# Conditional adapter on one core: the order of batch 0's up products, and where SyncE reads its expert numbers

## The chip, the core and the metric

The kernel runs on one core of a Trainium2 chip. The metric is the device time of one execution in microseconds (us); lower is better. Three runs of the kernel before gave 66.93, 67.00 and 68.86 us, median 67.0.

## The reference

Four batches of 512 tokens with 512 features each; every batch b picks one of three experts, `stream[b]`, and all matrices and vectors come from that expert.

```
Wd, bd = W_down[stream], b_down[stream]     # 512 x 256
Wu, bu = W_up[stream], b_up[stream]         # 256 x 512
h = einsum('bsh,bhk->bsk', x, Wd) + bd
h = gelu(h)                                  # exact
h = einsum('bsk,bkh->bsh', h, Wu) + bu
h = x + h
out = layernorm(h) * ln_w[stream] + ln_b[stream]   # over the 512 features, float32
```

## The kernel before, in words

**Precision.** Each float32 operand of a matmul is split into a high part (rounded to fp32r) and a low part (the rest). A product is then three matmuls: high x high, high x low of the second operand, low x high. So x becomes `x_hi`, `x_lo`, the down weights `wd_hi`, `wd_lo`, the up weights `wu_hi`, `wu_lo`, and the gelu output `hid_hi`, `hid_lo`. Buffers of these have two slots, chosen by b % 2. The raw `x_raw` and `w_raw` have one slot per batch.

**Engines.** ScalarE (ACT) makes most high parts (`hi_x`, `hi_wd`, `hi_wu`), runs gelu twice for each half j of the hidden features (once into `hid_hi`, once in place into PSUM), and copies the rows of x into `y_ps` as the residual (`copy_rows`). GpSimd (POOL) makes the low parts of the weights and of most of x (`lo_wu` L279, `lo_wd` L274, `lo_x` L268) and the power of -0.5 for the layernorm (`inverse_std`, L284). VectorE (DVE) makes `hid_lo` (L434; in halves L440), and does the layernorm of each tile t of 128 tokens in `y_ps`: statistics (L445), moments (L449), `var_eps` (L453, for two tiles at once), centring (L462), and the result (L472). TensorE (PE) does the products. SyncE (SP) issues most transfers.

**Order.** Every engine has its own program, written out by hand, and waits on semaphores; an engine never passes a waiting instruction. PE, for each of batches 0 to 2: the down stage (`down`, 12 matmuls for each of j = 0, 1), then the up stage: for each of four tiles t and both j, `up` issues hid_hi x wu_hi (L645), hid_hi x wu_lo (L647), for j=0 the bias product (L653), and `up_low` the product of hid_lo (L665). The last low product of a tile signals `y_done`, and DVE's statistics wait for it. The first `up` of each j waits for `hid_hi`, `wu_hi` and `wu_lo` of that j. From batch 1 on the first product of a tile waits for `copied`, which ACT signals after DVE's result of the same tile of the batch before (`norm_done`). Batch 3 is done in halves of 256 tokens.

POOL after `lo_wu` of batch 0: for batch 1 `lo_x`, `lo_wd`, `lo_x`, `lo_wd` (two of its four x parts are made by DVE), then `inverse_std` of batch 0's tiles 0 and 1, of tiles 2 and 3, then `lo_wu(1, 0)`, `lo_wu(1, 1)`, four `lo_x` and two `lo_wd` of batch 2, and so on for each batch. `inverse_std` waits for DVE's `var_eps`.

DVE in batch 0: statistics and moments of tiles 0 and 1, their var_eps, centring of both, the same up to var_eps for tiles 2 and 3, results of tiles 0 and 1, `hid_lo` of batch 1's j=0, centring of tiles 2 and 3, result of tile 2, `hid_lo` of j=1, result of tile 3.

SP reads batch 0's expert number from DRAM, issues its weights (L223, L224, L198) and batch 1's x (L192), then reads the other three numbers from DRAM (L228), then issues batch 1's weights (L195, L198), the layernorm rows, batch 2's x and the rest. ACT has loaded the same numbers into the SBUF tile `index` at the start (L377, semaphore `index_in`), for DVE, which builds the selection of bias rows from them.

Of the kernel before, what the change touches and what calls it, by code (L numbers as in the profile page):

```python
# [13 lines left out]
DMA = 16  # L14
# [3 lines left out]
def conditional_adapter_kernel(  # L18
# [7 lines left out]
    out: bass.AP,  # L26
):
    B, _, _, HALF, S = x_cols.shape
    KT = 2 * HALF
    H = KT * P  # L30
    BN = (weights.shape[2] - BIAS_PAD) // (2 * KT * P) * P
    JT = BN // P
    TT = S // P
# [15 lines left out]
    with ExitStack() as ctx:  # L49
        def sb(name, shape, dt=F32):  # L50
            return ctx.enter_context(nc.sbuf_tensor(name, shape, dt, align_bytes=64))

        def sem(name):
            return ctx.enter_context(nc.semaphore(name))
# [13 lines left out]
        index = sb("index", [P, B], expert_of_batch.dtype)  # L68
# [43 lines left out]
        index_in = sem("index_in")  # L112
# [61 lines left out]
        def rows_of(b):  # L174
            return x_raw[:, b - 1, :, :].rearrange("q k s -> q (k s)").rearrange("q (t h) -> q t h", h=H)
# [7 lines left out]
        @block.sync  # L183
        def _(sp):
            expert = [sp.value_load(expert_of_batch[0:1, 0:1], min_val=0, max_val=weights.shape[0] - 1)]

            def row_of(b):
                return weights[bass.ds(expert[b], 1), :, :].rearrange("e q n -> (e q) n")

            def load_x(b, c):  # L190
                ks = slice(HALF * c, HALF * (c + 1))
                sp.dma_start(x_raw[:, b, ks, :], x_cols[b, c]).then_inc(x_in[b][c], DMA)  # L192

            def load_wd(b):
                sp.dma_start(w_raw[:, b, 0:WD_END], row_of(b)[:, 0:WD_END]).then_inc(wd_in[b], DMA)  # L195

            def load_wu(b):
                sp.dma_start(w_raw[:, b, WU0:WROW], row_of(b)[:, WU0:WROW]).then_inc(wu_in[b], DMA)  # L198

            def load_ln(b):  # L200
                sp.dma_start(ln_gb[:, b, :, :].rearrange("q a h -> q (a h)"),
                             ln_rows[bass.ds(expert[b], 1), :].to_broadcast([P, 2 * H])).then_inc(ln_in[b], DMA)

            def load_rows(b):
                if b == 1:

                    sp.wait_ge(early_x_lo_done, KT)
                    sp.wait_ge(hid_ps_done, 1)
                else:

                    sp.wait_ge(x_lo_done, KT * (b - 1) - HALF)
                    if b == 2:
                        sp.wait_ge(early_x_lo_done, EARLY)
                sp.dma_start(rows_of(b), x_rows[b]).then_inc(rows_in[b], DMA)

            def store(b):
                for c in range(2):
                    ts = slice(2 * c, 2 * c + 2)
                    sp.wait_ge(norm_done, TT * b + 2 * c + 2)
                    sp.dma_start(out_rows[b, :, ts, :], result[:, b % 2, ts, :]).then_inc(stored[b][c], DMA)  # L220


            sp.dma_start(w_raw[:, 0, 0:HALF * BN], row_of(0)[:, 0:HALF * BN]).then_inc(first_wd_in[0], DMA)  # L223
            sp.dma_start(w_raw[:, 0, HALF * BN:WD_END], row_of(0)[:, HALF * BN:WD_END]).then_inc(first_wd_in[1], DMA)  # L224
            load_wu(0)
            load_x(1, 0)
            load_x(1, 1)
            _, others = nc.values_load_multi_w_load_instructions(  # L228
                expert_of_batch[0:1, 1:B], engines=(mybir.EngineType.SP,), min_val=0, max_val=weights.shape[0] - 1)
            expert.extend(others)  # L230
            load_wd(1)
            load_wu(1)
            load_ln(0)
            load_x(2, 0)
            load_x(2, 1)
            load_rows(1)
            load_wd(2)
            load_wu(2)
            load_ln(1)
            load_x(3, 0)  # L240
            load_x(3, 1)
            load_rows(2)
            load_wd(3)
            load_wu(3)
            load_ln(2)
            load_ln(3)
            store(0)
            load_rows(LAST)
            for b in range(1, LAST):
                store(b)  # L250
            for t in range(TT):
                if t == SHARED_T:
                    sp.wait_ge(shifted, 1)
                else:
                    sp.wait_ge(last_norm_done, LAST_ON_DVE.index(t) + 1)
                sp.dma_start(out_rows[LAST, :, t, :], result[:, LAST % 2, t, :]).then_inc(stored_last[t], DMA)

            for b in range(LAST):
                for c in range(2):
                    sp.wait_ge(stored[b][c], DMA)  # L260
            for t in range(TT):
                sp.wait_ge(stored_last[t], DMA)
# [287 lines left out]
        def _(pe):  # L550
# [38 lines left out]
            def down(b, j, first):  # L589
                p = b % 2  # L590
                cols = slice(j * P, (j + 1) * P)
                for k in range(KT):
                    if first:
                        wd_hi_ready(b)
                        x_hi_ready(b, k)
                    nc.tensor.matmul(hid_ps[:, p, j, :], wd_hi[:, p, k, cols], x_hi[:, p, k, :],  # L596
                                     start=(k == 0), stop=False)
                    if first:
                        x_lo_ready(b, k)
                    nc.tensor.matmul(hid_ps[:, p, j, :], wd_hi[:, p, k, cols], x_lo[:, p, k, :],  # L600
                                     start=False, stop=False)
                    if first:
                        wd_lo_ready(b, k)
                    last = nc.tensor.matmul(hid_ps[:, p, j, :], wd_lo[:, p, k, cols], x_hi[:, p, k, :],  # L604
                                            start=False, stop=(k == KT - 1))
                last.then_inc(hid_ps_done, 1)
# [25 lines left out]
            def up(b, t, j, low=True):  # L632
                p = b % 2
                rows = slice(t * P, (t + 1) * P)
                n = JT * b + j + 1
                if b and j == 0:

                    pe.wait_ge(copied, TT * (b - 1) + t + 1)
                if b == LAST and t >= 2:
                    n += JT  # L640
                if t == 0 or (t == 2 and b == LAST):
                    pe.wait_ge(hid_hi_done, n)
                    pe.wait_ge(wu_hi_done, b + 1)
                    pe.wait_ge(wu_lo_done, JT * b + j + 1)
                nc.tensor.matmul(y_ps[:, t, :], hid_hi[:, p, j, rows], wu_hi[:, p, j, :],  # L645
                                 start=False, stop=False, skip_group_check=True)
                nc.tensor.matmul(y_ps[:, t, :], hid_hi[:, p, j, rows], wu_lo[:, p, j, :],  # L647
                                 start=False, stop=False, skip_group_check=True)
                if j == 0:
                    if (b, t) == (0, 0):  # L650
                        pe.wait_ge(pick_done, B)
                        pe.wait_ge(bias_parts_done, 1)
                    nc.tensor.matmul(y_ps[:, t, :], pick[:, b, :], bias_parts[:],  # L653
                                     start=False, stop=False, skip_group_check=True)
                if low:
                    up_low(b, t, j)

            def up_low(b, t, j):
                p = b % 2
                n = JT * b + j + 1  # L660
                if b == LAST and t >= 2:
                    n += JT
                if t == 0 or (t == 2 and b == LAST):
                    pe.wait_ge(hid_lo_done, n)
                last = nc.tensor.matmul(y_ps[:, t, :], hid_lo[:, p, j, t * P:(t + 1) * P], wu_hi[:, p, j, :],  # L665
                                        start=False, stop=(j == JT - 1), skip_group_check=True)
                if j == JT - 1:
                    last.then_inc(y_done, 1)
# [7 lines left out]
            for b in range(LAST):  # L676
                if b == 0:
                    down_whole(0)
                else:
                    down(b, 0, True)  # L680
                down(b, 1, b == 0)
                up(b, 0, 0)
                up(b, 1, 0)
                up(b, 0, 1, low=False)
                up(b, 1, 1, low=False)
                up_low(b, 0, 1)
                up_low(b, 1, 1)
                for t in range(2, TT):
                    for j in range(JT):
                        up(b, t, j)  # L690
# [43 lines left out]
```

## Time and profile before

| | |
|---|---|
| median of three runs | 67.0 us |
| the profiled execution's own time | 66.88 us |
| its span, first to last instruction | 65.2 us |
| mean granted TensorE clock | 0.961 of full speed |
| busy: PE, DVE, POOL, ACT | 54.7, 52.1, 41.6, 32.4 us |
| bytes moved | 17.92 MB |

Times below are from the start of the span. In a timeline row the first number is the start, the second the busy time, `xN` the number of instructions merged, and the brackets at the end tell how long the engine idled before it and what released it. Ends of matmuls are modelled, so the distance between starts says more of PE's pace than the busy time does. SPq and ACTq rows are the issuing of a transfer; its data lands later.

### The profile page before, as it was taken

What the parts mean: (1) busy time and instruction counts of PE and PEld (TensorE: products, weight loads), DVE (VectorE), ACT (ScalarE), POOL (GpSimd) and SP (SyncE); (2) the same over time, 40 slices, a digit from 0 to 9 for tenths busy, and PEclk for the clock granted to TensorE, in tenths of its full rate; (3) what the DMA queues carried; (4) which work ended last, traced back from release to release, by engine and by line L of the source; (5) the groups of instructions that cost most, each with busy time, mean ns of one, the idle gap of its engine ahead of it and who ended that gap; (6) DMA issues with size and microseconds to landing.
All of it is one profiled execution on the core that took longest, in us unless ns stands there. A gap on an engine that the chain in (4) does not pass through costs nothing. (4 is left out here: it accounts for less than half of the span.)

```text
span 65.2 us, 914 instructions
## 1 busy us (share of the span) xinstructions
PE 54.7 (84%) x254; PEld 43.8 (67%) x254; DVE 52.1 (80%) x103; ACT 32.4 (50%) x51; POOL 41.6 (64%) x50
## 2 busy tenths in 40 slices
PE   0999899939999999999999999999997999960000
PEld 0979446818888888878888888788995797830000
DVE  0049999658999996979998597999999999999900
ACT  0160306998821539999800999940469038040000
POOL 5600070197999569999999999999389111346300
PEclk9999999999999999999999999999999999999555
DMA  0898989279999999999999999996005234400850
GB/s 0 236 405 251 303 272 372 103 180 396 289 345 435 425 412 418 415 407 438 395 412 402 415 415 427 432 405 274 25 0 239 83 146 176 161 0 0 308 177 8
DMA packets 5058, 17.92 MB, mean 275 GB/s; under 512 B 694, under 2 KB 694, under 8 KB 4668
## 3 DMA queue, kind: packets, MB, share of 16 engines
q1 hardware_dynamic: 4608, 16.80, 66.9%
q10 hardware_dynamic: 444, 1.06, 4.7%
q14 instruction: 4, 0.03, 0.3%
q8 instruction: 2, 0.03, 0.2%
HBM read 13.66 MB, written 4.19 MB: 274 GB/s over the span
## 5 line engine op out<-in xcount | busy, mean ns | idle before, releaser
L645 PE MATMUL y_ps<-wu_hi,hid_hi 128*128 128x512 f32 x32 | 12.8, 401 | 1.4 <-ACT hid_hi L362 1.0
L268 POOL TENSOR_TENSOR x_lo<-x_raw,x_hi 128x512 fp32r<-128x512 f32 x10 | 12.9, 1313 | 0.4 <-ACT x_hi L342 0.4
L647 PE MATMUL y_ps<-wu_lo,hid_hi 128*128 128x512 f32 x32 | 12.5, 390 | 0.0
L284 POOL TENSOR_TENSOR rstd<-var_eps,minus_half 128x2 f32<-128x2 f32 (+1 forms) x10 | 6.4, 642 | 9.5 <-DVE var_eps L453 9.5
L279 POOL TENSOR_TENSOR wu_lo<-w_raw,wu_hi 128x512 fp32r<-128x512 f32 x8 | 10.5, 1334 | 3.0 <-ACT wu_hi L352 3.0
L665 PE MATMUL y_ps<-wu_hi,hid_lo 128*128 128x512 f32 x32 | 12.0, 391 | 0.0
L462 DVE SCALAR_TENSOR_TENSOR y_ps<-y_ps,mean_var,ln_gb 128x512 f32<-128x512 f32 x16 | 11.4, 748 | 0.0
L472 DVE SCALAR_TENSOR_TENSOR result<-y_ps,rstd,ln_gb 128x512 f32<-128x512 f32 x15 | 10.9, 746 | 0.4 <-POOL rstd L284 0.2
L445 DVE BATCH_NORM_STATS2 stats<-y_ps 128x6 f32<-128x512 f32 x16 | 10.5, 684 | 0.0
L645 PEld LDWEIGHTS y_ps<-wu_hi,hid_hi 128*128 128x128 f32 x32 | 6.0, 188 | 3.8 <-ACT hid_hi L362 1.4
L274 POOL TENSOR_TENSOR wd_lo<-w_raw,wd_hi 128x512 fp32r<-128x512 f32 x6 | 8.3, 1388 | 0.0
L596 PE MATMUL hid_ps<-x_hi,wd_hi 128*128 128x512 f32 x20 | 8.2, 410 | 0.0
L604 PE MATMUL hid_ps<-x_hi,wd_lo 128*128 128x512 f32 x20 | 7.8, 390 | 0.0
L600 PE MATMUL hid_ps<-x_lo,wd_hi 128*128 128x512 f32 x20 | 7.8, 389 | 0.0
L357 ACT ACTIVATE y_ps<-x_raw 128x512 f32<-128x512 f32 x12 | 7.0, 604 | 0.0
L665 PEld LDWEIGHTS y_ps<-wu_hi,hid_lo 128*128 128x128 f32 x32 | 5.9, 188 | 1.5 <-DVE hid_lo L434 0.3
L434 DVE TENSOR_TENSOR hid_lo<-hid_ps,hid_hi 128x512 fp32r<-128x512 f32 x6 | 4.2, 692 | 3.3 <-ACT hid_ps L364 3.3
L647 PEld LDWEIGHTS y_ps<-wu_lo,hid_hi 128*128 128x128 f32 x32 | 6.0, 188 | 1.1
L362 ACT ACTIVATE hid_hi<-hid_ps,w_raw 128x512 fp32r<-128x512 f32 x6 | 4.1, 682 | 5.3 <-PE hid_ps L604 5.3
L342 ACT ACTIVATE x_hi<-x_raw 128x1024 fp32r<-128x1024 f32 x5 | 5.3, 1061 | 2.6 <-DMA x_raw<-x_cols 2.6
L426 DVE CAST x_hi<-x_raw 128x512 fp32r<-128x512 f32 x6 | 2.5, 422 | 4.7 <-DMA x_raw<-x_cols 4.7
L653 PE MATMUL y_ps<-bias_parts,pick 128*128 128x512 f32 x16 | 6.3, 394 | 0.0
(51 smaller groups left out, 91.8 us busy)
## 6 DMA issues: line engine op xcount, KB each, us to landing
x_raw<-x_cols SPq DMA_DIRECT2D x6, 512.0 KB, 7.8
x_raw<-x_rows SPq DMA_DIRECT2D x3, 1024.0 KB, 11.4
out<-result SPq DMA_DIRECT2D x6, 512.0 KB, 7.4
w_raw<-weights SPq DMA_DIRECT2D x4, 512.0 KB, 8.7
ln_gb<-ln_rows SPq DMA_DIRECT2D x4, 512.0 KB, 14.2
w_raw<-weights SPq DMA_DIRECT2D x3, 516.0 KB, 10.6
x_raw<-x_cols ACTq DMA_DIRECT2D x2, 512.0 KB, 3.8
out<-result SPq DMA_DIRECT2D x4, 256.0 KB, 2.5
```

The costliest lines, as they stand in the source:

```text
L268: nc.gpsimd.tensor_tensor(x_lo[:, b % 2, k, :], x_raw[:, b, k, :], x_hi[:, b % 2, k, :].bitcast(F32), ALU.subtract).then_inc(x_lo_done, 1)
L274: nc.gpsimd.tensor_tensor(wd_lo[:, p, k0:k1, :], raw_wd(b, k0, k1), wd_hi[:, p, k0:k1, :].bitcast(F32), ALU.subtract).then_inc(wd_lo_done, 1)
L279: nc.gpsimd.tensor_tensor(wu_lo[:, b % 2, j, :], raw_wu(b, j, j + 1)[:, 0, :], wu_hi[:, b % 2, j, :].bitcast(F32), ALU.subtract).then_inc( ...
L445: nc.vector.bn_stats(stats[:, b % 2, t, :], y_ps[:, t, :]).then_inc(stats_done, 1)
L462: nc.vector.scalar_tensor_tensor(out=y_ps[:, t, :], in0=y_ps[:, t, :], scalar=mean_var[:, p, t, 0:1], in1=ln_gb[:, b, 0, :], op0=ALU.subtract,
L472: nc.vector.scalar_tensor_tensor(out=result[:, p, t, :], in0=y_ps[:, t, :], scalar=rstd[:, p, t:t + 1], in1=ln_gb[:, b, 1, :], op0=ALU.mul ...
L596: nc.tensor.matmul(hid_ps[:, p, j, :], wd_hi[:, p, k, cols], x_hi[:, p, k, :], start=(k == 0), stop=False)
L600: nc.tensor.matmul(hid_ps[:, p, j, :], wd_hi[:, p, k, cols], x_lo[:, p, k, :], start=False, stop=False)
L604: last = nc.tensor.matmul(hid_ps[:, p, j, :], wd_lo[:, p, k, cols], x_hi[:, p, k, :], start=False, stop=(k == KT - 1))
L645: nc.tensor.matmul(y_ps[:, t, :], hid_hi[:, p, j, rows], wu_hi[:, p, j, :], start=False, stop=False, skip_group_check=True)
L647: nc.tensor.matmul(y_ps[:, t, :], hid_hi[:, p, j, rows], wu_lo[:, p, j, :], start=False, stop=False, skip_group_check=True)
L665: last = nc.tensor.matmul(y_ps[:, t, :], hid_lo[:, p, j, t * P:(t + 1) * P], wu_hi[:, p, j, :], start=False, stop=(j == JT - 1), skip_grou ...
```

## The change

Two edits.

1. PE, batch 0's up stage. Before, tiles 0 and 1 go first, with the low products of j=0 in place and those of j=1 after both, then tiles 2 and 3 one after the other. Now all 20 products without `hid_lo` are issued first, tile by tile with j=0 and j=1, and then the eight products with `hid_lo`. Batches 1 to 3 keep their order.
2. SP reads the expert numbers of batches 1 to 3 from the tile `index` in SBUF, one load for each, after a wait for `index_in`; before, it read them from DRAM in one block. The place in SP's order is the same.

```
@@ SP
             load_x(1, 0)
             load_x(1, 1)
-            _, others = nc.values_load_multi_w_load_instructions(
-                expert_of_batch[0:1, 1:B], engines=(mybir.EngineType.SP,), min_val=0, max_val=weights.shape[0] - 1)
-            expert.extend(others)
+
+            sp.wait_ge(index_in, DMA)
+            for b in range(1, B):
+                expert.append(sp.value_load(index[0:1, b:b + 1], min_val=0, max_val=weights.shape[0] - 1))
             load_wd(1)
             load_wu(1)
@@ PE
                 down(b, 1, b == 0)
+                if b == 0:
+                    for t in range(TT):
+                        for j in range(JT):
+                            up(b, t, j, low=False)
+                    for t in range(TT):
+                        for j in range(JT):
+                            up_low(b, t, j)
+                    continue
                 up(b, 0, 0)
                 up(b, 1, 0)
```

PE before, the start of batch 0's up stage. L645 and L647 are the two products of hid_hi, L653 the bias, L665 the low product.

```order
L645 MATMUL y_ps<-wu_hi,hid_hi 128x512 [waits wu_lo_done,wu_hi_done,hid_hi_done]
L647 MATMUL y_ps<-wu_lo,hid_hi 128x512
L653 MATMUL y_ps<-bias_parts,pick 128x512 [waits bias_parts_done,pick_done]
L665 MATMUL y_ps<-wu_hi,hid_lo 128x512 [waits hid_lo_done]
L645 MATMUL y_ps<-wu_hi,hid_hi 128x512
L647 MATMUL y_ps<-wu_lo,hid_hi 128x512
L653 MATMUL y_ps<-bias_parts,pick 128x512
L665 MATMUL y_ps<-wu_hi,hid_lo 128x512
L645 MATMUL y_ps<-wu_hi,hid_hi 128x512 [waits wu_lo_done,wu_hi_done,hid_hi_done]
L647 MATMUL y_ps<-wu_lo,hid_hi 128x512
```

PE now, the same place; the lines of the program are one higher (L646 stands for L645, and so on).

```order
L646 MATMUL y_ps<-wu_hi,hid_hi 128x512 [waits wu_lo_done,wu_hi_done,hid_hi_done]
L648 MATMUL y_ps<-wu_lo,hid_hi 128x512
L654 MATMUL y_ps<-bias_parts,pick 128x512 [waits bias_parts_done,pick_done]
L646 MATMUL y_ps<-wu_hi,hid_hi 128x512 [waits wu_lo_done,wu_hi_done,hid_hi_done]
L648 MATMUL y_ps<-wu_lo,hid_hi 128x512
```

The wait for the second half of wu_lo (j=1) stood at the ninth matmul of the stage and stands at the fourth; the low products follow as one run of eight behind the twentieth matmul, so tile 0's last product is the 22nd instead of the 13th.

SP, between the issue of batch 1's x (L192) and of its weights (L195).

```order
 L192 DMA x_raw<-x_cols 128x1024 x2
-L228 TENSOR_LOAD expert_of_batch_ptr
-L228 REGISTER_ALU
-L228 TENSOR_LOAD expert_of_batch
-L228 ISA x6
+L231 TENSOR_LOAD index
+L231 ISA x2
+L231 TENSOR_LOAD index
+L231 ISA x2
+L231 TENSOR_LOAD index
+L231 ISA x2
 L195 ISA
```

Two loads from DRAM, of the pointer and of the numbers, became three loads from the SBUF tile; the ISA rows are the checks of the range.

## Rows read from the trace of the kernel before

**Rows 1.** The page: busy time of each engine, and POOL's busy tenths in 40 slices.

```profile
PE 54.7 (84%) x254; PEld 43.8 (67%) x254; DVE 52.1 (80%) x103; ACT 32.4 (50%) x51; POOL 41.6 (64%) x50
...
POOL 5600070197999569999999999999389111346300
```

**Rows 2.** The view of waits: us in total, times, longest.

```profile
POOL rstd L284 <- DVE var_eps L453: 9.5, 6, 2.8
```

**Rows 3.** Timeline of PE: batch 0's up, then the down and up stages that follow.

```profile
14.47 0.47 PE L645 MATMUL y_ps<-wu_hi,hid_hi 128*128 128x512 f32 x1 [1.00 <-ACT hid_hi L362]
14.78 0.40 PE L647 MATMUL y_ps<-wu_lo,hid_hi 128*128 128x512 f32 x1
...
17.33 0.62 PE L665 MATMUL y_ps<-wu_hi,hid_lo 128*128 128x512 f32 x2
...
20.97 0.39 PE L596 MATMUL hid_ps<-x_hi,wd_hi 128*128 128x512 f32 x1
...
26.41 0.39 PE L645 MATMUL y_ps<-wu_hi,hid_hi 128*128 128x512 f32 x1
...
34.62 0.39 PE L604 MATMUL hid_ps<-x_hi,wd_lo 128*128 128x512 f32 x1
...
45.64 0.38 PE L624 MATMUL hid_ps<-x_hi,wd_lo 128*128 128x256 f32 x1
```

**Rows 4.** Timeline of POOL; the second row is line L279's, ns min/median/max.

```profile
12.72 2.86 POOL L279 TENSOR_TENSOR wu_lo<-w_raw,wu_hi 128x512 fp32r<-128x512 f32 x2 [3.02 <-ACT wu_hi L352]
...
L279 POOL TENSOR_TENSOR wu_lo<-w_raw,wu_hi x8: 1288/1296/1612, 12.7 to 49.4; 128x512 fp32r<-128x512 f32 x8
...
23.39 0.70 POOL L284 TENSOR_TENSOR rstd<-var_eps,minus_half 128x2 f32<-128x2 f32 x1 [1.25 <-DVE var_eps L453]
24.06 1.30 POOL L279 TENSOR_TENSOR wu_lo<-w_raw,wu_hi 128x512 fp32r<-128x512 f32 x1
...
32.86 1.32 POOL L274 TENSOR_TENSOR wd_lo<-w_raw,wd_hi 128x512 fp32r<-128x512 f32 x1
...
44.26 1.32 POOL L274 TENSOR_TENSOR wd_lo<-w_raw,wd_hi 128x512 fp32r<-128x512 f32 x1
```

**Rows 5.** Timeline of DVE; the fifth row is line L453's, ns min/median/max.

```profile
17.75 1.30 DVE L445 BATCH_NORM_STATS2 stats<-y_ps 128x6 f32<-128x512 f32 x2
...
19.37 0.87 DVE L453 TENSOR_SCALAR var_eps<-mean_var 128x2 f32<-128x2 f32 x1
20.16 1.40 DVE L462 SCALAR_TENSOR_TENSOR y_ps<-y_ps,mean_var,ln_gb 128x512 f32<-128x512 f32 x2
...
23.08 0.17 DVE L453 TENSOR_SCALAR var_eps<-mean_var 128x2 f32<-128x2 f32 x1
...
L453 DVE TENSOR_SCALAR var_eps<-mean_var x10: 153/168/1314, 19.4 to 60.3; 128x2 f32<-128x2 f32 x6, 128x1 f32<-128x1 f32 x4
...
48.65 0.74 DVE L440 TENSOR_TENSOR hid_lo<-hid_ps,hid_hi 128x256 fp32r<-128x256 f32 x2
...
61.17 0.75 DVE L472 SCALAR_TENSOR_TENSOR result<-y_ps,rstd,ln_gb 128x512 f32<-128x512 f32 x1
```

**Rows 6.** Timeline of ACT: wd_hi of batch 1, first copies, gelu in batch 3.

```profile
16.06 1.06 ACT L346 ACTIVATE wd_hi<-w_raw 128x1024 fp32r<-128x1024 f32 x1 [0.17 <-DMA w_raw<-weights]
...
25.04 1.12 ACT L357 ACTIVATE y_ps<-x_raw 128x512 f32<-128x512 f32 x2
...
48.21 0.44 ACT L372 ACTIVATE hid_ps<-hid_ps,w_raw 128x256 f32<-128x256 f32 x1
```

**Rows 7.** SP's issues; the index's transfer, us to landing; GB/s in 40 slices.

```profile
5.11 0.91 SPq L192 DMA_DIRECT2D x_raw<-x_cols  x2
12.38 0.35 SPq L195 DMA_DIRECT2D w_raw<-weights  x1
...
index<-expert_of_batch ACTq DMA_DIRECT2D x1, 2.0 KB, 4.4
...
GB/s 0 236 405 251 303 272 372 103 180 396 289 345 435 425 412 418 415 407 438 395 412 402 415 415 427 432 405 274 25 0 239 83 146 176 161 0 0 308 177 8
```

## The prediction, made before the change was run

> **What bounds the kernel now.** I read the page first. TensorE (PE) is busy 84% of the span, VectorE (DVE) 80%, and GpSimd (POOL), busy only 64% overall, shows nines without a gap from slice 16 to slice 27 [rows 1]. So three engines are nearly full, and the question is which one hands its lateness to which. The view of waits answers part of it: POOL waits six times, 9.5 us in all, for DVE's var_eps [rows 2]. POOL works in program order, so everything behind such a wait moves with it.
>
> Then the timelines, one engine at a time. PE is fed without a gap: from 14.78 to 20.97 it makes 27 starts, 0.229 us apart [rows 3]. Where it waits, or nearly waits, it is for POOL. Its up stage of batch 0 starts at 14.47, 0.14 us after the first wu_lo is done (12.72 + 1.61 = 14.33; the longest product of that line is this one) [rows 3, 4]. In batch 2's down stage the second half of wd_lo is done at 32.86 + 1.32 = 34.18 and the matmul that wants it starts at 34.62: 0.44 us of slack. In batch 3 the same product is done at 44.26 + 1.32 = 45.58 and its matmul starts at 45.64: no slack [rows 3, 4]. Between 24.06 and 45.58 POOL never pauses. It is therefore nearly critical from 24.06 on, and what sets the 24.06 is DVE: POOL idles 1.25 us before 23.39, until the var_eps of batch 0's tiles 2 and 3 is there [rows 4]. Last, DVE: it is busy with few holes to its last result at 61.17, and only that result's store follows [rows 5].
>
> **PE order, the first stall.** All 28 matmuls of the stage stay. Before, a product of j=1 is first wanted as the ninth, at 14.78 + 7 x 0.23 = 16.40. Now it is the fourth, due at 15.25, and it waits for the second wu_lo, done at 12.72 + 2.86 = 15.58 [rows 4]. With the same 0.14 us behind it, it starts at 15.72. A matmul after a gap takes 0.31 us to the next start (14.47 to 14.78), each later one 0.229 [rows 3]. The down stage of batch 1 is 24 starts behind 16.03: 21.53, against 20.97. Term: +0.56 us on PE.
>
> **PE order, DVE gets its first tile later.** Before, tile 0 is finished by the low product that starts at 17.33, and DVE's first statistics start at 17.75 [rows 3, 5]. Now that product is the 17th start behind 16.03, so 19.93, and with some 0.4 us of its own it ends near 20.33. DVE starts at about 20.38, 2.63 us later; its order is fixed, and it has nothing else to do meanwhile. Before, its var_eps of tiles 0 and 1 starts 1.62 us behind the statistics (19.37) and takes 0.87 us, where its sister at 23.08 takes 0.17 [rows 5]. Now it would start at 22.00, when POOL has finished its products and stands idle, and take 0.17: 0.70 us is given back. The centring that stood at 20.16 starts at 22.11. The var_eps of tiles 2 and 3 is 2.92 us behind it (20.16 to 23.08): 25.03. POOL starts its power at 25.34 and wu_lo of batch 1 at 26.01, against 23.39 and 24.06 [rows 4]. Term: +1.95 us on POOL.
>
> The Trainium skill has a rule for the 0.70: by "SBUF — State Buffer", section "Who interferes with whom", VectorE in a two-port mode and GpSimd shut each other out for a whole instruction. By that rule the refund comes; were 0.87 us the cost of the operation itself, the POOL term would be 2.65. The trace agrees with the rule so far: L453 has a median of 0.168 and a longest of 1.314 us [rows 5].
>
> **How the lateness travels.** wu_lo of batch 1 is done at 26.01 + 1.30 = 27.31, PE starts the up stage at 27.45 instead of 26.41, and with 0.08 of the restart it is 1.12 late. ACT's copies into PSUM wait for DVE's results: 25.9 instead of 25.04 [rows 6], 0.9 late, so they stay inside PE's 1.12. wd_lo of batch 2 is done at 34.18 + 1.95 = 36.13 and its matmul is due at 34.62 + 1.12 = 35.74: PE is then 1.65 late. wd_lo of batch 3 is done at 45.58 + 1.95 = 47.53, and since nothing was spare there PE is 2.0 late. ACT's gelu of the next half ends at 48.21 + 0.44 + 2.0 = 50.65 [rows 6]. DVE's second small subtraction, at 48.98 before (the pair runs from 48.65 to 49.39, 0.41 each), starts near 50.7, 1.72 us late [rows 5]. From there DVE runs to the end. POOL and PE win some of theirs back in batch 3, where POOL waits for DVE anyway, but DVE sets the end. Sum: +0.56 and +1.95 do not add, they meet; what reaches the end is **+1.7 us** on the profiled execution's own 66.88 us (span 65.2 and 1.7 around it): 68.6. That execution is 0.12 under the median of the runs, 67.0; I leave the sum as it is.
>
> **SyncE's reads.** Removed is a block with two loads from DRAM and their checks; added are a wait for the index's transfer and three loads from SBUF. SP has issued its last x transfer at 5.11 + 0.91 = 6.02 and issues batch 1's weights at 12.38, 6.36 us later. The index's transfer is ACT's third issue, right at the start of the program, and lands 4.4 us after it [rows 7]; I allow it 2.2 us for its start, so it is there by 6.6 and the wait is 0.6 us at most. The load from SBUF is not in this trace. At the low end it costs nothing, and SP issues near 6.6; at the high end each costs half the old block, 3.18, and SP issues at 16.1. I take less than 1.9 each, which keeps the issue before 12.38, since the nearest small steps on SP are under 1 us and the old block ran while the queue was full. An early issue fills a hole: slices 7 and 8 moved 103 and 180 GB/s where about 400 is usual, 0.84 MB or 2.1 us of transfer [rows 7]. The x transfers ahead in the queue still land first. ACT waits 0.17 us for the weights at 16.06 [rows 6], but behind it POOL is busy with x_lo. I book 0; the cover is POOL's order, and without it 0.17 would come back.
>
> The Trainium skill, "Runtime: NRT & Kernel Launch", section "Instruction fetch mechanics", puts a register load at about 200 ns per register. The old block took far longer, so the trace does not agree; by that figure three SBUF loads are over before 8 us, and the sum stays at 68.6.
>
> **Rivals.** A. Only the first stall reaches the end: +0.56, 67.4. For it: PE and POOL both waited a little before, which can absorb. Against: POOL's nines [rows 1]. It decides if wu_lo of batch 1 slips less than 0.6 us (PE's own 0.56 and the 0.06 spare at 45.64). B, the other side. The hole in the queue was what held the chain, and filling it moves everything of batch 1 and 2 up by its 2.1 us: 68.6 - 2.1 = 66.5, not slower. For it: the hole, and ACT's 0.17 at 16.06. Against: no later wait of PE or POOL is for a transfer. It decides if batch 1's weights gate POOL's first wd_lo. C. Slow loads: from 1.9 us each the weights come late, and at 3.18 everything behind them slips 3.7. The rows that ACT copies at 25.04 then come near 28.5, and PE, late by over 2 us there, is over 3 late once the gelu queued behind the copies is through: 70.2. D. DVE loses all its blocked var_eps, also the longest one, whose 1.31 us are 1.14 too many [rows 5]: 68.6 - 1.1 = 67.5. Against it: DVE waits for ACT at 50.65 anyway, which takes the refund.
>
> **How the numbers follow.** Forecast 0.72, A 0.10, B 0.05, C 0.06, D 0.07. The forecast's own range is 68.0 to 69.2, give or take one blocked var_eps; some 0.22 of its 0.72 lies under 68.34, the line of 2% (about what a measurement of this kernel tells from no change) over 67.0. Slower: 0.50 + 0.06 and a little of D's and A's tails, 0.58. Within 2%: 0.22 + 0.10 + 0.04 + 0.06 less those tails, 0.39. Faster: 0.03, the best of B. The range 67.3 to 69.4 takes in A and D.
>
> **What would show it.** A PE gap near 15.3 to 15.7; first statistics of DVE near 20.4; POOL's wu_lo of batch 1 near 26.0; the down stages of batches 2 and 3 waiting for wd_lo; batch 1's weights issued before 12.38 with POOL no earlier for it; DVE's last result starting near 62.9. I am wrong if wu_lo of batch 1 starts before 25, or if PE enters batch 3's down stage less than 1 us late.

## The result, and the profile after

The changed kernel takes **68.46 us** (median of 9 runs, 68.17 to 68.80); the kernel before, run beside it, 66.86 us (10 runs). The ratio is 1.024, with a 95% interval of 1.022 to 1.026: slower. The profiled execution took 68.84 us (span 67.1), 1.96 us above that of before. A few executions of any kernel here come out slower as a whole (for instance 68.86 us of the kernel before, 69.13 of e3 and 69.92 of e4 below): the medians count them, the ratios and the spreads named below leave them out.

The page of the changed kernel: busy time of each engine, POOL's and the transfers' 40 slices.

```profile
PE 56.4 (84%) x254; PEld 44.9 (67%) x254; DVE 51.6 (77%) x103; ACT 32.4 (48%) x51; POOL 41.7 (62%) x50
...
POOL 5500070296999507999999999999997003237300
...
GB/s 0 283 351 279 218 290 391 412 420 395 432 427 402 418 408 417 420 399 419 405 415 425 378 403 247 34 268 54 0 10 312 0 56 256 156 0 0 272 198 9
```

The counts of instructions are the same for all five, and DVE and POOL are busy as long as before, within 0.5 us [rows 1]. PE shows 1.7 us more for the same 254 matmuls; 0.9 of it lies ahead of the first up product (12.03 us of PE work between 2 us and that product, 11.13 before), and a matmul behind a gap is a little longer (0.47 for 0.39 us). The loss is in waits. The view of waits of the changed kernel (us in total, times, longest):

```profile
POOL rstd L285 <- DVE var_eps L454: 10.8, 6, 3.7
...
DVE stats L446 <- PE y_ps L666: 2.3, 1, 2.3
...
PE y_ps L646 <- POOL wu_lo L280: 1.2, 3, 0.6
```

The second row is new, and the first has grown by 1.3 us [rows 2]. In what order they follow each other, the timelines tell. From PE on, the changed kernel's lines are one higher than before. First PE:

```profile
14.77 0.47 PE L646 MATMUL y_ps<-wu_hi,hid_hi 128*128 128x512 f32 x1 [0.59 <-POOL wu_lo L280]
...
16.00 0.47 PE L646 MATMUL y_ps<-wu_hi,hid_hi 128*128 128x512 f32 x1 [0.31 <-POOL wu_lo L280]
...
20.01 2.00 PE L666 MATMUL y_ps<-wu_hi,hid_lo 128*128 128x512 f32 x8
21.85 0.39 PE L597 MATMUL hid_ps<-x_hi,wd_hi 128*128 128x512 f32 x1
...
27.75 0.47 PE L646 MATMUL y_ps<-wu_hi,hid_hi 128*128 128x512 f32 x1 [0.29 <-POOL wu_lo L280]
...
36.44 0.50 PE L605 MATMUL hid_ps<-x_hi,wd_lo 128*128 128x512 f32 x1 [0.22 <-POOL wd_lo L275]
...
47.87 0.39 PE L625 MATMUL hid_ps<-x_hi,wd_lo 128*128 128x256 f32 x1
```

This execution enters the up stage at 14.77 instead of 14.47 [rows 3], 0.30 us later, before anything that the change's PE order touches. Over all kernels below that first product starts between 14.12 and 14.77, so a comparison of two profiles should take it off. I use one measure throughout: **the way from the first up product to the start of DVE's last result**. Before it is 61.17 - 14.47 = 46.70 us [rows 3, 5], now 63.13 - 14.77 = 48.36: 1.66 us more, against 1.60 in the medians. It is one execution for each kernel, so where it and the median differ, both are given. Next DVE, then POOL:

```profile
20.67 1.30 DVE L446 BATCH_NORM_STATS2 stats<-y_ps 128x6 f32<-128x512 f32 x2 [2.33 <-PE y_ps L666]
...
22.29 0.17 DVE L454 TENSOR_SCALAR var_eps<-mean_var 128x2 f32<-128x2 f32 x1
...
25.33 0.17 DVE L454 TENSOR_SCALAR var_eps<-mean_var 128x2 f32<-128x2 f32 x1
...
45.00 0.34 DVE L454 TENSOR_SCALAR var_eps<-mean_var 128x2 f32<-128x2 f32 x1
...
50.93 0.42 DVE L441 TENSOR_TENSOR hid_lo<-hid_ps,hid_hi 128x256 fp32r<-128x256 f32 x1 [0.70 <-ACT hid_ps L373]
...
63.13 0.75 DVE L473 SCALAR_TENSOR_TENSOR result<-y_ps,rstd,ln_gb 128x512 f32<-128x512 f32 x1
```

```profile
22.60 0.70 POOL L285 TENSOR_TENSOR rstd<-var_eps,minus_half 128x2 f32<-128x2 f32 x1 [0.60 <-DVE var_eps L454]
25.64 0.70 POOL L285 TENSOR_TENSOR rstd<-var_eps,minus_half 128x2 f32<-128x2 f32 x1 [2.33 <-DVE var_eps L454]
26.30 2.55 POOL L280 TENSOR_TENSOR wu_lo<-w_raw,wu_hi 128x512 fp32r<-128x512 f32 x2
...
35.08 1.30 POOL L275 TENSOR_TENSOR wd_lo<-w_raw,wd_hi 128x512 fp32r<-128x512 f32 x1
...
46.50 1.31 POOL L275 TENSOR_TENSOR wd_lo<-w_raw,wd_hi 128x512 fp32r<-128x512 f32 x1
```

Read down the last fence: against [rows 4] POOL's power is 2.25 us late, its wu_lo of batch 1 2.24, its wd_lo of batches 2 and 3 2.22 and 2.24; 0.30 of each is the later start. The same number four times is the sign of an engine that runs without slack in program order: what it waited once, it carries.

SyncE: how its reads of the expert numbers ran, in ns, before (L228) and now (L231), and the transfer that follows now:

```profile
L228 SPq TENSOR_LOAD <-expert_of_batch_ptr x1: 4020/4020/4020, 6.1 to 6.1; - x1
...
L228 SPq TENSOR_LOAD <-expert_of_batch x1: 1215/1215/1215, 10.2 to 10.2; - x1
```

```profile
L231 SPq TENSOR_LOAD <-index x3: 262/264/460, 6.1 to 7.4; - x3
```

```profile
8.13 0.34 SPq L195 DMA_DIRECT2D w_raw<-weights  x1
```

The block that took 6.36 us takes 2.0, the weights of batch 1 are issued 4.2 us earlier [rows 7], and slices 7 and 8 carry 412 and 420 GB/s where they carried 103 and 180. PE starts no earlier for it.

### The profile page after: what moved, and what is told of

Same layout as the page of the kernel before. It is cut to its first block and busy times, and to the rows that moved or that the text cites. A ratio compares the mean times of both kernels' runs of the same rounds, so it can differ in the third digit from the quotient of the medians.

```text
span 67.1 us, 914 instructions
## 1 busy us (share of the span) xinstructions
PE 56.4 (84%) x254; PEld 44.9 (67%) x254; DVE 51.6 (77%) x103; ACT 32.4 (48%) x51; POOL 41.7 (62%) x50
## 5 line engine op out<-in xcount | busy, mean ns | idle before, releaser
L646 PE MATMUL y_ps<-wu_hi,hid_hi 128*128 128x512 f32 x32 | 13.0, 406 | 1.2 <-POOL wu_lo L280 1.2
L666 PE MATMUL y_ps<-wu_hi,hid_lo 128*128 128x512 f32 x32 | 11.1, 392 | 0.0
L646 PEld LDWEIGHTS y_ps<-wu_hi,hid_hi 128*128 128x128 f32 x32 | 6.0, 188 | 3.9 <-issue 1.7
```

## The experiments

Each kernel is one step from another of the table; none leaves work out. P stands for the prediction's theory: DVE gets its first tile late, POOL waits for DVE's var_eps in program order, and everything behind that wait is late. S says that PE's own stall is what reaches the end, R that the reads take part. Q holds DVE's late start itself to be the cost, whatever POOL's order. P2 is P with a second route through ACT. "Way" is the measure defined above, from the profiled execution of each.

| kernel | PE order of batch 0 | other edit | median us (runs) | ratio to before [95%] | way us |
|---|---|---|---|---|---|
| before | old | | 66.86 to 67.04 | 1 | 46.70 |
| changed | new | | 68.46 (9) | 1.024 [1.022, 1.026] | 48.36 |
| e1 | new | old reads | 68.39 (4) | 1.020 [1.016, 1.023] | 48.34 |
| e2 | old | | 67.02 (10) | 0.999 [0.997, 1.002] | 46.72 |
| e3 | j=0 of all tiles first | | 68.29 (4) | 1.022 [1.015, 1.030] | 47.74 |
| e4 | low products behind each tile | | 67.39 (10) | 1.005 [1.002, 1.009] | 47.75 |
| e5 | new | POOL's wu_lo(1) first | 68.67 (4) | 1.025 [1.021, 1.029] | 48.53 |
| e9 | old | 128x1 | 66.39 (8) | 0.991 [0.987, 0.995] | 46.37 |
| e10 | old | 128x1, POOL's wu_lo(1), (3) first | 66.63 (10) | 0.997 [0.995, 1.000] | 46.40 |
| e11 | as e4 | 128x1 | 67.32 (10) | 1.006 [1.003, 1.008] | 46.95 |
| e12 | new | 128x1, POOL as e5 | 67.15 (7) | 1.005 [1.000, 1.011] | 47.26 |
| e13 | new | as e12, ACT eased | 67.34 (9) | 1.009 [1.005, 1.013] | 47.28 |
| e14 | new | 128x1, ACT eased | 68.04 (4) | 1.021 [1.015, 1.026] | 48.10 |
| e15 | old | 128x1, x_hi early | 66.60 (10) | 0.997 [0.993, 1.000] | 46.35 |

All but before and e1 have the new reads. "128x1" stands for a var_eps made for one tile at a time, and a kernel with it has to be compared with e9, not with before. A change counts as certain here from 2% on: of e1, e3 and e14 the intervals reach over that line, and the differences under 1% rest on their intervals alone.

**The two halves of the change.** e1 has the new PE order and the old block of reads, e2 the reverse.

> The new PE order in batch 0, with the expert numbers read from DRAM as before. Theory P (the order makes DVE start its statistics 2.6 us late, POOL waits for var_eps and hands that on): all of the loss is here, so 68.4 us, ratio 1.02 to 1.027; POOL's wu_lo of batch 1 starts near 26.0, DVE's last result near 62.9. Rival R (the early reads take part in the loss, since the changed kernel's profile stands 0.3 us later than before already at the first up product, 14.77 against 14.47): 68.1, and the first up product back at 14.47.

> The old PE order, with the expert numbers read from SBUF. Theory P: no change, 66.85 us, ratio 0.997 to 1.003; batch 1's weights are issued near 8.1 instead of 12.4, ACT's wait of 0.17 us at 16.06 is gone, POOL's wu_lo of batch 1 stays near 24.06. Rival R: 67.15, everything 0.3 us later from the first up product on. Rival B (the filled hole in the queue moves the chain up): 66.0 or less.

The order carries all of the loss, the reads none: their ways are 48.34 and 46.72 us, those of the changed kernel and of before to 0.02. In e2 the queue's hole is filled as well, and the kernel is no faster, so rival B falls, and R with it: e2 starts its up stage at 14.47 with the new reads, e1 at 14.16 without them. One thing in e2 was not as expected: POOL starts wu_lo of batch 1 at 24.38, 0.32 later than before [rows 4]. Its first wu_lo started 0.32 later too (13.04 against 12.72) but took 1.3 us instead of 1.61, so PE's first up product stands at 14.47 in both. The end does not feel these 0.32 us of POOL. e1's POOL has the same wait as the changed kernel:

```profile
25.04 0.70 POOL L284 TENSOR_TENSOR rstd<-var_eps,minus_half 128x2 f32<-128x2 f32 x1 [2.34 <-DVE var_eps L453]
```

**The late tile without the stall, and the stall without the late tile.** e3 swaps two loops, so that j=1 is wanted only as the 13th product:

```
-                    for t in range(TT):
-                        for j in range(JT):
+                    for j in range(JT):
+                        for t in range(TT):
                             up(b, t, j, low=False)
```

e4 puts each tile's low products right behind it:

```
                     for t in range(TT):
                         for j in range(JT):
                             up(b, t, j, low=False)
-                    for t in range(TT):
                         for j in range(JT):
                             up_low(b, t, j)
```

> The changed kernel, but batch 0's products without hid_lo go first for j=0 over all four tiles and then for j=1; the low products still come last. The fourth product no longer wants the second wu_lo, so PE's stall of 0.56 us goes and tile 0 still ends with the 22nd product. Theory P: DVE starts 0.5 us earlier than in the changed kernel and POOL, PE and the end with it: 67.9 us, ratio 1.013 to 1.018. Rival S (the stall itself is the loss, what DVE does is hidden): 66.85, ratio 1.00.

> The changed kernel, but the two low products of each tile follow right behind that tile's other five, so tile 0 ends with the seventh product of the stage instead of the 22nd. The fourth product still waits for the second wu_lo, so PE's stall of 0.5 us stays. Theory P: DVE's first statistics start near 17.8 as before (its own x_lo ends there) and POOL's wu_lo of batch 1 near 24.1; PE is 0.5 us late, which meets slack of 0.44 before POOL's products and shifts DVE's second small subtraction by 0.2: 67.05 us, ratio 1.00 to 1.006. Rival S: 68.4, since the stall is untouched.

DVE's first statistics in e3, and PE's stall in e4:

```profile
19.93 1.29 DVE L446 BATCH_NORM_STATS2 stats<-y_ps 128x6 f32<-128x512 f32 x2 [1.89 <-PE y_ps L666]
```

```profile
15.80 0.47 PE L646 MATMUL y_ps<-wu_hi,hid_hi 128*128 128x512 f32 x1 [0.31 <-POOL wu_lo L280]
```

Without the stall the kernel is still slower by 2.2% (1.5 to 3.0; the three usual executions took 68.05 to 68.33 us), and with the stall alone by 0.5%: S would have had it the other way round. e3's expectation of 67.9 was too low for its median of 68.29; its profiled execution, the fastest of its four at 68.05, fits it. How much of the stall the median feels once the tile is late is not settled by four runs. e4's way is 1.03 us longer than e2's, its median only 0.37: its profiled execution, at 67.97 us, was the slowest of its usual ones (67.12 to 67.97), and the profile shows what comes on top of a stall of some 0.5. DVE's var_eps in batch 1, and then POOL:

```profile
31.87 1.22 DVE L454 TENSOR_SCALAR var_eps<-mean_var 128x2 f32<-128x2 f32 x1
```

```profile
36.24 0.70 POOL L285 TENSOR_TENSOR rstd<-var_eps,minus_half 128x2 f32<-128x2 f32 x1 [1.27 <-DVE var_eps L454]
```

A var_eps that takes 0.17 us elsewhere takes 1.22 here, and POOL waits for the next one, where in e2 it did not wait.

**POOL's order.** If POOL's wait is the link, POOL should be freed of it. e5 moves the two wu_lo of batch 1 ahead of the second power of batch 0, in the changed kernel:

```
             for b in range(B):
-                for j in range(JT):
-                    lo_wu(b, j)
+                if b not in (1,):
+                    for j in range(JT):
+                        lo_wu(b, j)
...
                     inverse_std(b, 0, 2)
+                    if b + 1 in (1,):
+                        for j in range(JT):
+                            lo_wu(b + 1, j)
                     inverse_std(b, 2, TT)
```

> The changed kernel with one POOL step moved: batch 1's two wu_lo products go ahead of the power for batch 0's tiles 2 and 3, so POOL's big products no longer stand behind the late var_eps. PE order and DVE order are those of the changed kernel, DVE still starts near 20.4. Theory P (POOL carries the lateness): POOL's x_lo of batch 2 starts near 26.6 instead of 28.8; PE keeps its own 0.56 and some 0.4 from ACT's late copies and gelu, which meets slack: 67.5 us, ratio 1.005 to 1.013. Rival Q (the late DVE holds PE through the copies into PSUM and hid_lo, whatever POOL does): 68.4.

A miss: 68.67 us, which is nearer to rival Q's number. POOL's wu_lo moved from 26.30 to 23.08 as meant, but the lateness found two other ways in. POOL in e5, then DVE:

```profile
31.32 2.55 POOL L269 TENSOR_TENSOR x_lo<-x_raw,x_hi 128x512 fp32r<-128x512 f32 x2 [1.07 <-ACT x_hi L347]
...
37.05 0.69 POOL L285 TENSOR_TENSOR rstd<-var_eps,minus_half 128x2 f32<-128x2 f32 x1 [1.27 <-DVE var_eps L458]
```

```profile
32.69 1.21 DVE L458 TENSOR_SCALAR var_eps<-mean_var 128x2 f32<-128x2 f32 x1
```

2.34 us of waits in place of 2.33. Either P is wrong, or the slow var_eps hides its effect. So that had to be taken away first.

**The slow var_eps.** e9 (old PE order) splits each 128x2 var_eps of batches 0 to 2 into two of 128x1, the form that batch 3 has always had [rows 5]; e11 does it to e4, and e10 adds e5's POOL order, for batches 1 and 3, to e9:

```
-                shift_var(b, 0, 2)
+                shift_var(b, 0, 1)
+                shift_var(b, 1, 2)
...
-                shift_var(b, 2, 4)
+                shift_var(b, 2, 3)
+                shift_var(b, 3, 4)
```

> The old PE order with the SBUF reads, and var_eps made for one tile at a time (128x1) in batches 0 to 2, two instructions for each one of before. In the traces so far the 128x2 form took 0.17 us when GpSimd idled and 0.3 to 1.3 us when one of its large products ran; the 128x1 form always took 0.15, but stands only where GpSimd has no product. Theory L (the form with two elements needs something that GpSimd's product holds for its whole length, the form with one does not): all var_eps take 0.15 us, POOL waits 0.6 us less in batch 0, and since little of that is on PE's path: 66.7 us, ratio 0.993 to 0.999. Rival M (any form waits for a running GpSimd product): some 128x1 instructions take 0.3 to 1.3 us, and the time is 67.0 or more.

> The old PE order with the SBUF reads, var_eps for one tile at a time, and wu_lo of batches 1 and 3 ahead of the second power of the batch before. Theory P with L: POOL idles neither 1.25 us in batch 0 nor before batch 3's wu_lo, PE loses its two waits of 0.6 us in all at batch 3's up stage, and DVE ends up to 0.4 us earlier: 66.5 us, ratio 0.990 to 0.997. If DVE alone sets the end whatever POOL does: 66.85, ratio 1.00.

> e4_stall_only (PE's stall kept, tile 0 finished at once) with var_eps for one tile at a time. e4 gave 67.12 to 67.97 us over ten runs, and its profile, one of the slow ones, shows a var_eps of batch 1 that took 1.22 us and POOL waiting for the next one. Theory L: what spreads e4's runs is which var_eps meets a running GpSimd product; with the 128x1 form the median is 67.1 and the runs lie within 0.3 us. Rival M: median 67.4 and the same spread as e4.

All 16 var_eps of e9 (ns, min/median/max), and POOL's second power of batch 0:

```profile
L454 DVE TENSOR_SCALAR var_eps<-mean_var x16: 136/153/155, 19.1 to 59.6; 128x1 f32<-128x1 f32 x16
```

```profile
22.48 0.70 POOL L285 TENSOR_TENSOR rstd<-var_eps,minus_half 128x2 f32<-128x2 f32 x1 [0.36 <-DVE var_eps L454]
```

Not one is held up, though six of them, the pairs at 19.13, 30.65 and 42.55, run beside POOL's products, and POOL waits 0.36 us instead of 1.25 [rows 4]. e9 is 0.9% under before, and its interval, 0.987 to 0.995, stays clear of 1. On that floor POOL's order has nothing left to give: e10 came to 66.63 us, not the 66.5 expected, with e9's way. e11's way is 0.80 shorter than e4's, but its median is no lower: the 67.1 expected of it was a miss, and so were the runs within 0.3 us (0.46 came). That the held var_eps is what spreads the runs is not borne out either: with 128x1 throughout, e9's runs still spread over 0.94 us, e4's over 0.85.

**POOL's order again, with the slow var_eps gone.** e12 is e5 with 128x1. e13 adds an eased ACT order in batch 1 against e5's first new wait: the second x_hi of batch 2 ahead of the gelu, wd_hi ahead of the row copies. e14 has that ease and 128x1, but POOL's old order, so that e13 and e14 differ in the place of two wu_lo alone.

```
                     hi_x(b + 1, 0)
+                    if b == 1:
+                        hi_x(b + 1, 1)
                     gelu(b, 0)
+                    if b == 1:
+                        hi_wd(b + 1)
                     copy_rows(b, 0)
                     copy_rows(b, 1)
-                    hi_wd(b + 1)
+                    if b > 1:
+                        hi_wd(b + 1)
                     gelu(b, 1)
                     copy_rows(b, 2)
-                    hi_x(b + 1, 1)
+                    if b > 1:
+                        hi_x(b + 1, 1)
                     copy_rows(b, 3)
```

> e5_after_pool with var_eps for one tile at a time. e5's profile shows two new waits of POOL in place of the one removed: 1.07 us for ACT's second x_hi of batch 2 (31.32; it stands behind copies that wait for DVE's late results) and 1.27 us behind a var_eps that took 1.21. It also shows PE 1.39 us late at the first low product of j=1 in batch 1 (30.53 against 29.14), held by ACT's gelu behind the same copies. Theory P2 (two routes from the late DVE to the end: POOL's direct wait, worth 1.6 to 1.7 at the end, and ACT's copies in front of gelu, worth about 1.2; the larger one counts): the second POOL wait goes, POOL is 1.0 late, PE 1.4: 68.0 us, ratio 1.013 to 1.019. Theory P (POOL only): 67.4. Rival Q (the copies carry all of it): 68.6.

> e12 with ACT's order eased in batch 1 too: x_hi of batch 2 (second half) ahead of batch 1's first gelu, and wd_hi of batch 2 between that gelu and the copies, where ACT idled for DVE's result. Both routes of P2 are then eased: POOL no longer waits for x_hi, the second gelu comes some 0.6 us earlier, PE is 0.8 to 0.9 late: 67.5 us, ratio 1.004 to 1.011. Rival Q as in e12, since DVE is as late as before: 68.3.

> The changed kernel with ACT's order of e13 and var_eps for one tile at a time, but POOL's order untouched, so batch 1's wu_lo stands behind the late var_eps. Theory P2: the direct route alone is enough, 68.4 us, ratio 1.018 to 1.025. If ACT's route were the one that counts: 67.5.

POOL in e12, then in e14:

```profile
25.17 0.70 POOL L285 TENSOR_TENSOR rstd<-var_eps,minus_half 128x2 f32<-128x2 f32 x1
...
30.49 2.56 POOL L269 TENSOR_TENSOR x_lo<-x_raw,x_hi 128x512 fp32r<-128x512 f32 x2 [0.83 <-ACT x_hi L347]
...
44.89 1.29 POOL L275 TENSOR_TENSOR wd_lo<-w_raw,wd_hi 128x512 fp32r<-128x512 f32 x1
```

```profile
24.98 0.70 POOL L285 TENSOR_TENSOR rstd<-var_eps,minus_half 128x2 f32<-128x2 f32 x1 [2.23 <-DVE var_eps L460]
25.65 2.56 POOL L280 TENSOR_TENSOR wu_lo<-w_raw,wu_hi 128x512 fp32r<-128x512 f32 x2
```

With the same late first tile, e12 has no wait at the power and wd_lo of batch 3 at 44.89, where the changed kernel has it at 46.50; e14 has the 2.23 us wait back. The form alone, e5 against e12, is worth 1.52 us here: the held var_eps did hide the effect of POOL's order in e5.

What each part costs is read against e9, which has the same 128x1 form (66.39 us, way 46.37). The stall alone, e11, is 0.93 us of median and 0.58 of way behind it; the stall with the late tile and POOL freed, e12, 0.76 and 0.89; all of it, e14, 1.65 and 1.73. (Beside e12 and e14 the kernel before had a median 0.14 us lower than beside e9 and e11; taking that in, the medians give 0.90 and 1.79.) So Q falls: with POOL freed, DVE's late start adds between nothing (by the medians) and 0.31 us (by the ways) to the stall. But POOL's wait is not the whole loss either.

P2 said 68.0 for e12 and gave ACT's route 1.2 us; e12 came to 67.15. Easing ACT in e13 brought nothing, but here too one wait took the place of another. POOL's 0.83 us for x_hi is gone, and this stands in its place:

```profile
35.32 0.69 POOL L285 TENSOR_TENSOR rstd<-var_eps,minus_half 128x2 f32<-128x2 f32 x1 [1.03 <-DVE var_eps L464]
```

wd_lo of batch 3 comes 30.65 us behind the first up product in e13, 30.66 in e12. So the route is not worth 1.2 us; what it is worth is not shown.

**A better version?** e15 gives e9 the early x_hi alone.

> e9_reads_single (old PE order, SBUF reads, var_eps for one tile at a time; 66.39 us, 0.991) with the second half of batch 2's x_hi ahead of batch 1's first gelu. e9's profile shows no PE wait for POOL behind batch 0 and POOL waiting 1.1 us for x_hi twice: freeing one of these should do nothing for the end, 66.4 us, ratio 0.987 to 0.995.

It came to 66.60 us, a ratio of 0.997 and just outside the range expected, and is no better than e9; the two ways differ by 0.02 us.

## Why the prediction was right

The forecast was 68.6 us and slower; the median is 68.46. Step by step, times of the profile less the 0.30 us of its later start:

- **The first stall.** 15.72 was forecast, 15.70 came, and down of batch 1 at 21.55 against 21.53. The row of 14.47 names ACT's hid_hi as what ended the wait [rows 3], but the event of 14.35 is that of j=1; the half that this product needs was done at 13.21 (12.54 + 0.67). The prediction's reading, POOL's wu_lo at 14.33, is the right one.
- **DVE's first tile.** 20.38 forecast, 20.37 came. The refund of 0.70 us came in full: var_eps takes 0.17 at 22.29. The second one stands at 25.03, as forecast.
- **POOL.** 26.01 forecast, 26.00 came. e14 against e13 shows that this wait is a link: 0.70 us of median and 0.82 of way hang on it with all else the same. That is somewhat less than half of what e14 loses to e9 (1.65 and 1.73).
- **The travel.** Up of batch 1 27.45 against 27.45; wd_lo's matmul of batch 2 1.52 us late, against 1.65; wd_lo's matmul of batch 3 at 47.57, against 2.0 behind 45.64 [rows 3], so 47.64; DVE's second small subtraction at 50.63, against 50.7. The way to the end grew by 1.66 us, the term was 1.7.
- **"They do not add, they meet."** With POOL freed, what remains (e12, 1.005) is about what the stall alone costs (e11, 1.006, and e4, 1.005). So the loss has two parts, the stall and POOL's wait, the second 0.70 to 0.82 us; the prediction had the end set by POOL's route, with the stall covered by it. The total was forecast well, the parts were not forecast apart: with POOL freed its terms leave PE's 0.56 us, and e13 is 0.95 of median and 0.91 of way behind e9. The stall is also inside DVE's 2.63: in e3, without it, the first statistics come 5.30 us behind the first up product (19.93 - 14.63), in the changed kernel 5.90. What the stall costs is not pinned down: 0.37 us of median and 1.03 of way in e4 against e2, 0.93 and 0.58 in e11 against e9.
- **The reads.** 0 forecast, 0.02 us came (e2). The register load from SBUF, for which there was no row, takes 0.26 us, the first of three 0.46: at the low end of what was allowed, and rival C needed 1.9.
- **Rival A** was the first stall alone, 67.4: that is what e4 measures (67.39), and what the changed kernel is not. **Rival D** expected DVE to lose its slow var_eps: the longest did fall from 1.31 to 0.34 us (at 45.00), and DVE then waited 0.70 for ACT at 50.93, which was the reason given against D. What the forecast didn't see is a new slow one in batch 1, 1.26 us at 32.65 where before took 0.48; here it fell where POOL was not yet waiting.

The chances have a slip: B's 0.05 is used as 0.04 within 2% and 0.03 faster. It moves neither the forecast nor the range.

The weak place was chance more than mechanism. Whether a var_eps is held up depends on tenths of a us in two engines' timing, and I had let that count only for the width of the range. In e5 it decided the verdict. That the steps above agree to hundredths of a us is in part luck: e5 and e4 show what a held var_eps can add.

Open stays how much of e3's saved stall reaches the median, and what the stall alone is worth, for which medians and ways give 0.37 to 1.03 us.

## What to carry to other kernels

An order that fills a gap on the busiest engine also sets when the next engine gets its first piece: putting the parts that complete a tile last starved VectorE for 2.3 us, and somewhat less than half of the loss went on through an engine that was only 64% busy but had its work in a fixed order with no slack; most of the rest was the early stall on the busiest engine itself. Follow the first finished tile, not the sum of the work, and look for one delay that repeats unchanged down an engine's timeline. When an experiment that removes a wait brings nothing, look whether another wait of the same size has taken its place before giving up the theory (e5 and e13), and compare it with a kernel that has the same other edits (e12 with e9, not with before).

## What the hardware showed that I had not expected

- **A tiny VectorE instruction can be held for a whole GpSimd product, and its form decides it.** The 128x2 TENSOR_SCALAR takes 0.17 us alone and up to 1.31 beside a product of POOL. It ends just behind that product's boundary: in e4 at 31.87 + 1.22 = 33.09 us, where POOL's next product starts at 33.03; in the kernel before at 19.37 + 0.87 = 20.24 [rows 5], where POOL's next starts at 20.18. The 128x1 form took 136 to 155 ns in all 16 cases of e9, six of them beside a product. Two small instructions beat one: e9 is 0.63 us faster than e2. "SBUF — State Buffer", section "Who interferes with whom", of the Trainium skill tells of this lock between VectorE's two-port modes and GpSimd; it fits the 128x2 rows. That the 128x1 form escapes it is these runs' finding.
- **A register load's price depends on where it reads.** From SBUF it took 0.26 us (0.46 for the first). From DRAM, with the x transfers under way, the pointer took 4.02 us (3.30 in e1) and the numbers 1.22 (1.84). The same two loads for batch 0, at the start of the program, took 0.86 and 1.43 us:

```profile
L185 SPq TENSOR_LOAD <-expert_of_batch_ptr x1: 861/861/861, 0.8 to 0.8; - x1
L185 SPq TENSOR_LOAD <-expert_of_batch x1: 1426/1426/1426, 1.7 to 1.7; - x1
```

  So it is the pointer's load that grew. That the queued transfers are the reason is a guess; no run separates them.
- **The start of a profile moves.** The first up product came between 14.12 and 14.77 us over 14 profiles, as much as some effects here. Measured from that product to DVE's last result, the two pairs of kernels that should agree (before and e2, changed and e1) did so to 0.02 us, although e2's POOL ran 0.32 us later than before's in between. Part of the movement is the first wu_lo itself, for which that product waits: 1.61 us in the kernel before, 1.3 in e2.
